# Combine weights of the experts: one store and reads over all 128 partitions, with the bulk loads of the next experts held back until the reads have landed

**Profile.** The page is one execution under the profiler, slowest core; times in us unless marked ns, Lnnn a source line. Parts: engine busy times, 40 slices in busy tenths (PEclk is TensorE's granted clock), DMA queues, the critical chain, the costliest instruction groups (busy, mean ns, idle before and its releaser), DMA issues.

```text
span 267.4 us, 5593 instructions; the slowest of 8 cores (263.1 to 267.4 us)
## 1 busy us (share of the span) xinstructions
PE 243.3 (91%) x2000; PEld 196.7 (74%) x2000; DVE 193.5 (72%) x685; ACT 111.3 (42%) x259; POOL 105.9 (40%) x163
## 2 busy tenths in 40 slices
PE   7699999899899999999999999999989997786783
PEld 7347767689767997679988899778956784465573
DVE  5867699667989669884786967746566587747963
ACT  2468554332136314443224432255335722662362
POOL 2765303863249951075424455520036224412330
PEclk9999999799999999999999999999979999999888
DMA  5994003994047000492004000000000000000001
GB/s 152 267 368 142 0 0 106 228 344 178 1 131 190 2 0 1 136 332 116 0 11 151 2 0 0 4 0 2 2 0 1 2 1 0 0 2 1 1 12 29
DMA packets 6091, 19.51 MB, mean 73 GB/s; under 512 B 1600, under 2 KB 2544, under 8 KB 5680
## 3 DMA queue, kind: packets, MB, share of 16 engines
q1 hardware_dynamic: 6064, 19.16, 23.3%
HBM read 18.81 MB, written 0.34 MB: 72 GB/s over the span
## 4 chain that ended last, share of the span: by engine, by line
PE 66%; DVE 14%; DMA 7%; issue 5%; POOL 4%; ACT 2%; SPq 0%; POOLq 0%; DVEq 0%
PE ps L1663 13%; PE ps L1689 12%; PE ps L1664 11%; DMA work<-c_scratch 5%; PE ps L891 3%; PE ps L731 3%; PE ps L882 2%; PE ps L874 2%; PE ps L1104 1%; PE ps L1145 1%; PE ps L2091 1%; PE ps L1064 1%; PE ps L2076 1%; DMA c_scratch<-cw_rows 1%; POOL raw L663 1%
## 5 line engine op out<-in xcount | busy, mean ns | idle before, releaser
L1772 POOL TENSOR_TENSOR work<-work 128x256 f32<-128x256 f32 x64 | 45.4, 728 | 46.2 <-DMA work<-c_scratch 25.2
L1736 ACT ACTIVATE work<-ps 128x256 f32<-128x256 f32 x88 | 33.4, 382 | 65.1 <-PE ps L1664 64.8
L1785 DVE SCALAR_TENSOR_TENSOR work<-work,ps 128x256 f32<-128x256 f32 x88 | 36.5, 414 | 19.2 <-ACT work L1736 18.2
L1689 PE MATMUL ps<-raw,work 128*128 128x128 f32 x352 | 48.7, 278 | 1.6 <-POOL work L1772 1.6
L1689 PEld LDWEIGHTS ps<-raw,work 128*128 128x128 f32 x352 | 44.9, 192 | 5.2 <-POOL work L1772 2.4
L1663 PE MATMUL ps<-yT_expert,raw 128*128 128x256 f32 x144 | 45.3, 397 | 0.8 <-ACT vd L1305 0.6
L1664 PE MATMUL ps<-yT_expert,raw 128*128 128x256 f32 x144 | 43.8, 386 | 0.0
L1792 DVE SCALAR_TENSOR_TENSOR work<-work,ps 128x256 f32<-128x256 f32 x88 | 36.5, 415 | 1.7
L1664 PEld LDWEIGHTS ps<-yT_expert,raw 128*128 128x128 f32 x144 | 27.9, 194 | 3.9
L1663 PEld LDWEIGHTS ps<-yT_expert,raw 128*128 128x128 f32 x144 | 23.5, 192 | 5.2 <-DVE work L1792 1.8
L663 POOL TENSOR_TENSOR raw<-raw,minus_half 128x2 f32<-128x2 f32 (+3 forms) x13 | 10.8, 836 | 32.9 <-DVE raw L695 18.3
(11 more groups left out here) (252 smaller groups left out, 443.9 us busy)
## 6 DMA issues: line engine op xcount, KB each, us to landing
work<-c_scratch SPq DMA_DIRECT2D x16, 256.0 KB, 6.0
raw<-in_experts SPq DMA_DIRECT2D x3, 1152.0 KB, 14.1
raw<-in_experts SPq DMA_DIRECT2D x4, 768.0 KB, 9.8
work<-c_scratch SPq DMA_DIRECT2D x4, 512.0 KB, 5.8
raw<-in_experts SPq DMA_DIRECT2D x2, 960.0 KB, 13.2
w_x<-in_w_x SPq DMA_DIRECT2D x1, 896.0 KB, 16.7
w_c<-in_w_c SPq DMA_DIRECT2D x1, 576.0 KB, 8.9
raw<-in_experts_up SPq DMA_DIRECT2D x1, 512.0 KB, 11.4
```

The costliest lines, as they stand in the source:

```text
L1689: last = nc.tensor.matmul(d_bank[:, i * P:(i + 1) * P], prod[:, i * P:(i + 1) * P], weight(K, p, j, 2), start=False, stop=j == J - 1 and i ...
L1736: act.activation(V.th[n % 3], K.bank[up_bank(p, g, j)][:, 0:GC], ACT.Tanh, scale=0.5).then_inc(K.th_ready.sem, 1)
L1772: pool.tensor_tensor(prod, prod, V.c[:, r, :], ALU.mult).then_inc(K.hid_made.sem, 1)
L1785: dve.scalar_tensor_tensor(out=V.gate[n % 2], in0=V.th[n % 3], scalar=1.0, in1=bank[:, 0:GC], op0=ALU.add, op1=ALU.mult).then_inc(K.gate_m ...
```

**Starting point.**

- time, median of 3: 270.3 us (268.19 to 271.52)
- the profiled execution's own time: 269.15 us
- its span, the slowest core (core 5): 267.4 us (cores 263.1 to 267.4 us)
- PE / DVE / ACT / POOL busy: 91% / 72% / 42% / 40%
- chain that ended last: PE / DVE / DMA: 66% / 14% / 7%
- of it, DMA work<-c_scratch: 5%
- POOL L1772 idle until work<-c_scratch landed: 25.2 us, in 4 waits, the longest 10.6 us
- PE L1689 idle until POOL L1772 was done: 1.6 us, in 2 waits
- reads of 256 KB (16 of them), issue to landing: median 6.0 us
- reads of 512 KB (4 of them), issue to landing: median 5.8 us
- granted clock, core 0, 50 to 54 us: 1.00

**Reference program.**

```python
# block 0: 32 experts, top 6, two experts side by side on the 128 partitions
def expert_step(acc, inp):
    gu, dn, c = inp
    g = xf @ gu[:I].T
    u = xf @ gu[I:].T
    o = jax.nn.silu(g) * u @ dn.T
    return (acc + c[:, None] * o, None)
routed, _ = jax.lax.scan(expert_step, jnp.zeros_like(xf), (experts_gate_up, experts_down, combine.T))
...
# block 1: 8 experts of 256 hidden values, top 2
g = jnp.einsum('td,edh->teh', xf, w1)
u = jnp.einsum('td,edh->teh', xf, w3)
eo = jax.nn.silu(g) * u
moe_out = jnp.einsum('te,teh,ehd->td', cw, eo, w2)
```

**Modification.** For F0 one store of all 32 rows takes the place of two stores of 16. F0's reads, eight of 256 KB (four pieces, each of them once for the lower and once for the upper 64 partitions), become five over all 128 partitions: two of 2 rows a partition and three of 4. F1's two reads of 4 rows become three, of 2, 2 and 4. GpSimd waits at the start of each piece. SyncE waits for the last read of F0, group 0, before it issues the bulk load of F1's experts, and for the last read of F1, group 0, before that of F2's and F3's. The bytes are the same.

```diff
@@ -40,7 +40,7 @@
 ROUTED = {p: CHUNKS[p] - SHARED[p] for p in CHUNKS}
 SPREADS = {F0: 16, F1: 8, F2: 8}
 PRODS = 14
-SPREAD_PIECES = {F0: 4, F1: 2}
+SPREAD_PIECES = {F0: ((0, 2), (2, 4), (4, 8), (8, 12), (12, 16)), F1: ((0, 2), (2, 4), (4, 8))}
 YCS, YSS = 4, 4
 BATCHES = (0, 1), (1, 3), (3, 5), (5, 7), (7, 8)
 HID3 = 256
@@ -294,8 +294,8 @@
     K.ys_made = signal("ys_made", {F2: ROUTED[F2] - 1})
     K.ycT_psum = signal("ycT_psum", {F2: len(BATCHES)})
     K.yc_made = signal("yc_made", {F2: len(BATCHES)})
-    K.c_stored = signal("c_stored", {F0: 32, F1: 16})
-    K.c_loaded = {p: [[once(f"c_loaded_{p}_{g}_{i}") for i in range(SPREAD_PIECES[p])] for g in range(GROUPS)]
+    K.c_stored = signal("c_stored", {F0: 16, F1: 16})
+    K.c_loaded = {p: [[once(f"c_loaded_{p}_{g}_{i}") for i in range(len(SPREAD_PIECES[p]))] for g in range(GROUPS)]
                   for p in SPREAD_PIECES}
     K.down_done = signal("down_done", CHUNKS | {F3: N3})
     K.logits_psum = signal("logits_psum", per(1, *EXPERT))
@@ -559,10 +559,12 @@
             .then_inc(K.mask_loaded, 16)
     spread_weights(nc, sp, K, F0, 0)
     sp.wait_ge(K.k3T_psum, 1)
+    sp.wait_ge(K.c_loaded[F0][0][-1], 16)
     load_experts(F1)
     spread_weights(nc, sp, K, F0, 1)
     spread_weights(nc, sp, K, F1, 0)
     sp.wait_ge(K.down_done.sem, K.down_done.ended(F0, 1))
+    sp.wait_ge(K.c_loaded[F1][0][-1], 16)
     load_experts(F2)
     load(K.w1, "experts_up_3", K.experts_loaded[F3])
     load(K.w2, "experts_down_3", K.experts_loaded[F3])
@@ -581,23 +583,19 @@
 
 def spread_weights(nc, sp, K, p, g):
 
-    V, E, n = K.v[p], EXPERTS[p], SPREAD_PIECES[p]
+    V, E = K.v[p], EXPERTS[p]
     sp.wait_ge(K.cwT_ready.sem, K.cwT_ready.value(p, g, 1))
-    m = 2 if p == F0 else 1
-    for x in range(m):
-        sp.dma_start(K.scratch[p][g][x * E // m:(x + 1) * E // m, :], K.cw_rows[x:E:m, :]).then_inc(K.c_stored.sem, 16)
+    m = E // SPREADS[p]
+    rows = K.scratch[p][g].rearrange("(x r) q -> x r q", x=m)
+    sp.dma_start(rows.rearrange("x r q -> r x q"), K.cw_rows[0:E, :]).then_inc(K.c_stored.sem, 16)
     before = previous(p, g, (F0, F1))
     if before:
         sp.wait_ge(K.hid_made.sem, K.hid_made.ended(*before))
     sp.wait_ge(K.c_stored.sem, K.c_stored.ended(p, g))
-    rows, each = K.scratch[p][g], SPREADS[p] // n
-    for i in range(n):
-        for x in range(m):
-            part = half(x) if m == 2 else slice(0, P)
-            first = x * SPREADS[p] + i * each
-            sp.dma_start(V.c[part, i * each:(i + 1) * each, :],
-                         rows[first:first + each, :].unsqueeze(0).to_broadcast([P // m, each, GC]))\
-                .then_inc(K.c_loaded[p][g][i], 16)
+    for i, (lo, hi) in enumerate(SPREAD_PIECES[p]):
+        sp.dma_start(V.c[:, lo:hi, :].rearrange("p r q -> p (r q)"),
+                     rows[:, lo:hi, :].rearrange("x r q -> x (r q)").unsqueeze(1).to_broadcast([m, P // m, (hi - lo) * GC]))\
+            .then_inc(K.c_loaded[p][g][i], 16)
 
 
 def x_ready(engine, K, p, g):
@@ -1765,9 +1763,9 @@
             continue
         yield
         pool.wait_ge(K.prod_made.sem, K.prod_made.value(p, g, j + 1))
-        piece, fresh = divmod(r, SPREADS[p] // SPREAD_PIECES[p])
-        if fresh == 0 and (p == F0 or (j - SH) % 2 == 0):
-            pool.wait_ge(K.c_loaded[p][g][piece], 32 if p == F0 else 16)
+        starts = [lo for lo, _ in SPREAD_PIECES[p]]
+        if r in starts and (p == F0 or (j - SH) % 2 == 0):
+            pool.wait_ge(K.c_loaded[p][g][starts.index(r)], 16)
         prod = V.prod[chunk_number(p, g, j) % PRODS]
         pool.tensor_tensor(prod, prod, V.c[:, r, :], ALU.mult).then_inc(K.hid_made.sem, 1)
```

**Outcome.** Slower: a run takes 20.1% more time than it did.

The changed kernel takes 322.9 us (median of 4, 322.79 to 325.86) against 269.3 us: 53.6 us more, a ratio of 1.2006 with a 95% interval of 1.1945 to 1.2067. (269.3 us is the median of four executions of the kernel before; the 270.3 us from which the forecast started was that of the first three.) The forecast was 269.0 us with a range up to 271.2 us. Ratios leave out the few executions in which some cores ran long at a lower clock, and go by executions of the kernel before that were taken along with the run, so that they need not be the quotient of two medians given here.

What follows compares the result with a forecast made beforehand. TensorE was taken to set the pace. Core 5 gains 1.2 + 1.6 + 0.4 = 3.2 us, other named cores 0.2 to 0.7, the slowest of eight about 1: 270.3 - 1.3 = 269.0 us, range 266.3 to 271.2.

Steps and rivals of the forecast that it cites:

- the first piece lands 2 to 3 us sooner: F0's reads: one store saves 0.6 us, one 256 KB read for two another 0.6 us and half the bytes; covers TensorE's wait.
- the likeliest case: Whole kernel: 269.0 us, the slowest of eight cores falling by about 1 us; chance 0.90 for within 2%.
- the slower end that was named: Slowest core: TensorE, released sooner, idles on VectorE or ScalarE elsewhere, clock falls to 0.50; about 272 us.
- holding back the bulk loads costs nothing: Bulk loads behind F0's and F1's reads: wanted tens of microseconds later, so holding them costs nothing.
- waits of TensorE that would end: Core 5, TensorE's waits for GpSimd: 1.2 us in F0's first group and 0.4 us in F1's first end.
- a clock that would not fall: Core 5, after F0's first-group idling: the clock drop to 0.68 then 0.50 is avoided, saving 1.6 us of work.
- the wait was mostly hidden: GpSimd idles 25.2 us for weights, mostly hidden behind TensorE, which waits for it only 1.6 us on core 5.

**Why the prediction was wrong.**

**The main cause.** In F0, the first block's mixture, the change reads the weights of both halves of the partitions in one DMA, whose source pattern is [2, 64, row data]: two blocks in the scratch, each repeated 64 times. Such a read moved its data on about 2 of the 16 DMA engines: a DMA share of 0.13 and 53 GB/s, where the kernel before, with one read for each half, had 0.79 and 215 GB/s. Exactly two packets were in flight for 38.7 of the 42 us of the first group's reads. The 2 MB of each group so took some 40 us in place of about 10. With the merged reads alone put into the kernel before it took 323.0 us; with everything of the change but the merged reads it took 268.1 us; before and after are 269.3 and 322.9 us. And the cost follows the outermost count: with 4 blocks the share was 0.26, 512 KB landed in 4.99 us in place of 10.0, and the kernel took 285.0 us; with 16 blocks the share was 0.68 and it took 273.1 us. (The blocks were made by storing every row two or eight times.)

The Trainium skill states this in DMA: Bandwidth & Descriptors, section Why a DMA increments its semaphore by 16 and not by 1: the number of engines is the largest one up to 16 that divides the slowest dimension, other than 1, of both access patterns. By it a destination of 128 partitions and a source of 2, 4 or 16 blocks give 2, 4 and 16 engines. The shares of 0.13 and 0.26 agree for 2 and 4 (2/16 = 0.125, 4/16 = 0.25); the 0.68 of the last is above what 8 engines could show, and 15 to 17 packets were in flight for 7.7 of the 10.8 us of the second group's reads. It also fits F1's reads, whose source has one block, so that the repeat over 128 partitions is the slowest: 0.58 in the changed kernel.

**The step that failed: the estimate that with one read in place of two, behind one store, the first piece lands 2 to 3 us sooner.** The forecast priced a read by its bytes and its issue, from reads whose slowest dimension was the partitions, and took the rate for granted when the pattern changed. GpSimd started on the first piece at 51.31 us, 9.65 us after the issue of the reads, where it had been 6.20 us (41.90 to 48.10); and each piece behind it was late by more. With each half read by itself, and all else of the change kept, it was 4.77 us (42.00 to 46.77); counted from the issue of the store, so with what the single store saves, 6.69 us in place of 8.61. Even without the merge the estimate was thus a little high: 1.9 us, not 2 to 3. Neither the likeliest case nor the slower end that was named (272 us, by a clock loss of TensorE elsewhere) had this in it.

**How 30 us more of reading in each of two groups became 53.6 us of time.** On the slowest core TensorE's waits of two kinds grew by 38.5 us: for GpSimd's products to 19.8 us (1.6 before), and for the normed rows of the next expert stage to 20.7 us (0.4 before). The second is an indirect wait, which GpSimd's order makes. That wait in the kernel before (us, times, longest), then the timeline of the changed kernel, VectorE, GpSimd and TensorE:

```profile
PE ps L731 <- DVE expert_yt L655: 0.4, 1, 0.4
...
64.18 0.17 DVE L648 TENSOR_SCALAR expert_rstd<-expert_mv 128x2 f32<-128x2 f32 x1
...
79.25 0.71 POOL L661 TENSOR_TENSOR expert_rstd<-expert_rstd,minus_half 128x2 f32<-128x2 f32 x1
...
80.65 0.69 PE L729 MATMUL ps<-ident,expert_yt 128*128 128x128 f32 x2 [11.76 <-DVE expert_yt L653]
```

The variance was there at 64.35 us, but GpSimd came to it only at 79.25 us, behind products that waited for their weights. The rest goes with the clock: TensorE's busy time rose from 243.3 to 261.9 us for the same 2000 matmuls, with the granted clock down to 0.58 between 70 and 86 us, where it was busy for 5.35 of 16 us. 38.5 + 18.6 = 57.1 us, against 56.7 us between the two spans (324.1 and 267.4 us).

**That holding back the bulk loads costs nothing: right, as far as the runs show.** The changed kernel without the two waits took 326.1 us (ratio 1.2032, 1.1921 to 1.2143), so they are no part of the loss; and with a read for each half, where F1's experts were issued only at 56.70 us and not at 46.95 us, the kernel was no slower than before (ratio 0.9945). In the second block's mixture GpSimd's first product no longer waited for the reads, as forecast (10.6 us before); whether the held loads or the smaller first piece did that was not separated.

**The size of the rest: near, and in part by chance.** The forecast of 269.0 us was a gain of 1.3 us on 270.3 us, put together from waits of TensorE that would end and a clock that would not fall. All of the change but the merged reads gave 268.1 us, a ratio of 0.9945 (0.9903 to 0.9987), which is 1.5 us. The waits did end: GpSimd's wait for the reads fell from 25.2 to 12.0 us, of which TensorE had felt only 1.6 us on the slowest core, and TensorE's wait for GpSimd's products was gone. The gain is small because the wait was mostly hidden, as forecast. But this is not the kernel that was forecast, and which of store, pieces and held loads gives the 1.5 us was not separated, so the near match of 1.3 and 1.5 confirms no single term.

**What to carry to other kernels.**

Before merging DMAs, write out both access patterns and look at the outermost count: fewer and larger DMAs can be slower when that count is small. Here a count of 2 cost a factor of four in the rate and 20% of the kernel, 4 cost less, and 16 used all engines; no other counts were run. In a profile the sign is a long stretch of a small, constant DMA share (0.13 is two engines of sixteen) together with issues that hold the queue for microseconds each. Where two blocks went to two halves of the partitions, two DMAs with the partitions outermost were better than one (268.1 against 322.9 us).

**What the runs showed of the hardware.**

- The rate scaled with the engines in use: 52 GB/s at an outermost count of 2 and 105 GB/s at 4 (512 KB in 10.0 and in 4.99 us), some 26 GB/s for each engine. It did not go on like that: at a count of 16 the reads moved 158 GB/s in the first group.
- A DMA on two engines is slow to issue as well. Five such reads held SyncE's queue for 21.67 us, the longest single one for 12.07 us, where ten reads, one for each half, took 7.09 us. On four engines five reads took 7.66 us in the first group and only 2.81 us in the second. Three loads of another kind sent behind such reads took 12.60 us to issue (2.53 us before), so that the slow reads also block what stands behind them. Why an issue waits so long the trace does not show.
- The DMA share and the rate don't go together between shapes: at 0.79 the reads of the kernel before, in pieces of 4 rows, moved 215 GB/s, at 0.75 reads by halves in pieces of 2 and 4 rows moved 165 GB/s, both in F0's second group. This was not followed up.
